# Out-degrees read from the edge counts in place of a histogram of sources, small compares batched by eight, constants made beside the staging of edges

**Profiler page.** One profiled execution on the slowest core, in us unless ns is written; L12 is line 12 of the kernel. 1 busy time (PEld: TensorE's weight loads), 2 busy tenths in 40 slices (PEclk: granted clock), 3 DMA queues, 4 the chain that ended last, 5 costly groups with the idle time before them and its releaser, 6 DMA issues. The chain is left out here.

```text
span 11478.7 us, 151268 instructions
## 1 busy us (share of the span) xinstructions
PE 9102.1 (79%) x46689; PEld 5683.2 (50%) x46690; DVE 5972.6 (52%) x17155; ACT 3312.4 (29%) x5853; POOL 3964.2 (35%) x3599
## 2 busy tenths in 40 slices
PE   6884477777766999998999997887887777778775
PEld 6774111111112444444444446776776666767664
DVE  6664699999982000002000007666666666666666
ACT  2221477777760000001000003222222222222223
POOL 4333300000000000000000005777777777777775
PEclk9999999999998999999999998999999999999997
DMA  1001233333344555545555544222222222222223
GB/s 36 0 0 30 79 143 149 157 157 154 143 158 165 204 202 201 202 171 197 201 202 203 202 167 136 76 76 74 76 76 76 74 76 75 77 75 76 76 75 94
DMA packets 576189, 1381.02 MB, mean 120 GB/s; under 512 B 193254, under 2 KB 331723, under 8 KB 569311
## 3 DMA queue, kind: packets, MB, share of 16 engines
q1 hardware_dynamic: 466446, 1159.20, 29.2%
q0 software_dynamic: 109440, 217.84, 7.2%
HBM read 1018.23 MB, written 358.46 MB: 120 GB/s over the span
## 5 line engine op out<-in xcount | busy, mean ns | idle before, releaser
L1482 POOL DMA_INDIRECT t_rows<-table,t_ends x3224 | 3340.1, 1036 | 1009.3 <-issue 961.7
L963 PE MATMUL c_sums<-c_a,c_parts 125*128 125x500 bf16 x15000 | 3191.9, 374 | 66.6 <-DVE c_parts L948 66.6
L963 PEld LDWEIGHTS c_sums<-c_a,c_parts 125*128 125x128 bf16 x15000 | 1439.0, 96 | 1818.9 <-DVE c_parts L948 75.7
L790 PE MATMUL a_sums<-a_key_hot,a_lo_hot 128*128 128x500 bf16 x5000 | 1494.5, 381 | 626.7 <-DVE a_key_hot L778 626.7
L1583 PE MATMUL t_sums<-t_hot,t_msg_ad 128*128 x8000 | 1255.5, 322 | 902.7 <-DVE t_hot L1671 902.6
L1012 POOL DMA_INDIRECT r_rows<-table,r_ends x16 | 15.9, 995 | 5490.0 <-DMA r_ends<-in_edges 5485.8
L802 ACT ACTIVATE a_a_sb<-a_sums 128x1000 bf16<-128x1000 f32 x1250 | 1642.5, 1314 | 479.4 <-PE a_sums L790 479.4
L1583 PEld LDWEIGHTS t_sums<-t_hot,t_msg_ad 128*128 128x128 f32 x8000 | 1159.5, 231 | 1230.6 <-issue 1230.6
L778 DVE TENSOR_SCALAR a_key_hot<-a_key_tab,key_t 128x500 bf16<-128x500 f16 x5000 | 1700.7, 340 | 0.0
L1019 DVE MEMSET degree_rest<- 128x99 f32 x2 | 0.3, 141 | 3060.9 <-PEq L899 3060.9
L777 DVE TENSOR_SCALAR a_lo_hot<-a_lo_tab,lo_t 128x125 bf16<-128x125 bf16 x5000 | 1251.7, 250 | 0.0
(11 more groups left out here) (212 smaller groups left out, 6905.6 us busy)
## 6 DMA issues: line engine op xcount, KB each, us to landing
c_a<-a_dram SPq DMA_DIRECT2D x500, 1250.0 KB, 5.5
a_dram<-a_a_sb SPq DMA_DIRECT2D x50, 6250.0 KB, 17.0
t_scal<-in_edge_attr SPq DMA_DIRECT2D x403, 256.0 KB
t_rows<-table,t_ends POOLq DMA_INDIRECT x3224
c_x<-table SPq DMA_DIRECT2D x20, 625.0 KB
t_ends<-in_edges SPq DMA_DIRECT2D x403, 8.0 KB
t_attrs<-in_edge_attr SPq DMA_DIRECT2D x403, 16.0 KB
table<-h_x SPq DMA_DIRECT2D x4, 1536.0 KB
```

Source lines behind the costliest of these rows:

```text
L790: mm = pe.matmul(sums[:, n % (2 * PAIRS), 0:WCOLS], lo_hot[:, slot], key_hot[:, slot], start=v == 0, stop=v == 1)
L963: mm = pe.matmul(sums[s % 2][:], parts[:, k, i * HCH + h], a_sb[0:LO, n % ASLOTS, :, h], start=i == 0 and h == 0 and k == 0, stop=i == NHC ...
L1482: pool.indirect_dma_start(out=rows[:, slot, t, :], out_offset=None, in_=table, in_offset=bass.IndirectOffsetOnAxis(ap=ends[:, slot, t:t + ...
```

**Timings so far.**

| | before |
|---|---|
| median of 3 runs | 11484.98 us (11482.68 to 11489.63) |
| profiled execution: its time, its span | 11480.53 us, 11478.7 us |
| PE busy | 9102.1 us (79%) |
| DVE busy | 5972.6 us (52%) |
| ACT busy | 3312.4 us (29%) |
| POOL busy | 3964.2 us (35%) |
| mean granted clock of TensorE | 0.952 of full speed |

**Computes.**

```python
deg_out = segment_sum(ones, src, num_segments=N)
deg_in = segment_sum(ones, dst, num_segments=N)
dout = maximum(deg_out, 1.0) ** (-0.5)
din = maximum(deg_in, 1.0) ** (-0.5)

def _gcn_conv(x, src, dst, dout, din, W, b):
    m = (x * dout[:, None])[src]
    agg = segment_sum(m, dst, num_segments=N)
    return agg * din[:, None] @ W + b

h = _gcn_conv(x, src, dst, dout, din, W1, b1)
h = _gcn_conv(h, src, dst, dout, din, W2, b2)
```

**Patch.**

`first_table` goes. The constants, the bounds of the groups and the node vector are made in `find_windows`. In `count_edges` VectorE makes the small operands of four windows (eight halves) with one compare of 8 x 126 elements, from values stored twice side by side; the large operands are made one by one as before. TensorE adds up the evicted counts over all windows with two matmuls a pair of windows, whose stationary operand is the identity, into one more PSUM bank; the ring of evictions has three pairs of banks, not four. The row of in-degrees, now row 126, is loaded block by block behind the stores. `count_degrees` sums it with 98 matmuls of one column. The new `source_degrees` takes the out-degrees from the summed counts, passes over edges that the counts did not take (one group where all were taken), and stores them. The first `convolve_counts` reads x, multiplies it by dout, and stores the scaled table from ScalarE's queue; `norm_degrees` loads and turns the out-degrees for the later stages.

```diff
-RING = 8
-PAIRS = 4
+COUNTED = LO + 1
+BATCH = 4
+RING = 2 * BATCH * 2
+PAIRS = 3
+LAG = 2
...
-def first_table(nc, c, w, x, src, dst_groups, node_vec, table, bounds_dram, base_dram):
...
+def find_windows(nc, c, w, edge_rows, marks, dst_groups, node_vec, bounds_dram, base_dram, lo_pair, key_t):
...
             def _(sp):
                 sp.dma_start(marks_i[:], marks.rearrange("(p c) k -> p c k", p=P)).then_inc(landed, 16)
+                bounds.load(sp)
+                sp.wait_ge(vec_cleared, 1)
...
+                consts.load(sp)
+                bounds.store(sp)
...
+                consts.make_iotas(pool)
...
+                consts.make_masks(dve)
+                bounds.work_out(dve)
+                consts.scale_weights(dve)
+                dve.wait_ge(vec_ready, 1)
+                dve.tensor_copy(c.node_vec[:], vec_turned[:, 0:NB])
...
-                    dve.scalar_tensor_tensor(lo_t[:, :, at], hi[:, b], float(-LO), src, ALU.mult, ALU.add)
+                    for k in range(2):
+                        dve.scalar_tensor_tensor(lo_pair[:, at, :, k].rearrange("p w v -> p v w"), hi[:, b], float(-LO),
+                                                 src, ALU.mult, ALU.add)
...
-                for n in range(NW):
-                    if n >= RING // 2:
-                        dve.wait_ge(hot_used, n - (RING // 2 - 1))
-                    for v in range(2):
-                        slot = n * 2 % RING + v
-                        dve.tensor_scalar(lo_hot[:, slot, 0:LO], lo_tab[:], lo_t[:, v, n:n + 1], None, ALU.is_equal)
-                        last = dve.tensor_scalar(key_hot[:, slot], key_tab[:], key_t[:, v, n:n + 1], None,
-                                                 ALU.is_equal)
-                    last.then_inc(hot_ready, 1)
+                dve.wait_ge(tables, 3)
+                halves = [P, 2 * BATCH, (LO + 1) // 2, 2]
+                for i in range(NW // BATCH):
+                    at = i % 2 * 2 * BATCH
+                    if i >= 2:
+                        dve.wait_ge(hot_used, (i - 1) * BATCH)
+                    dve.tensor_tensor(
+                        lo_hot[:, at:at + 2 * BATCH, 0:LO + 1].rearrange("p s (l k) -> p s l k", k=2),
+                        lo_tab[:].rearrange("p (l k) -> p l k", k=2)[:, None].to_broadcast(halves),
+                        lo_pair[:, i * BATCH:(i + 1) * BATCH].rearrange("p w v k -> p (w v) k")[:, :, None, :
+                                                                                                ].to_broadcast(halves),
+                        ALU.is_equal)
+                    for n in range(i * BATCH, (i + 1) * BATCH):
+                        for v in range(2):
+                            last = dve.tensor_scalar(key_hot[:, n * 2 % RING + v], key_tab[:], key_t[:, v, n:n + 1],
+                                                     None, ALU.is_equal)
+                        last.then_inc(hot_ready, 1)
+                dve.wait_ge(pair_summed, NW // 2)
+                dve.tensor_reduce(c.out_degree[:], over_d[:, 0:WCOLS].rearrange("p (h d) -> p h d", h=HI), AX.X, ALU.add)
             @block.tensor
             def _(pe):
-                for n in range(NW):
-                    pe.wait_ge(hot_ready, n + 1)
-                    if n % 2 == 0 and n >= 2 * PAIRS:
-                        pe.wait_ge(pair_kept, n // 2 - (PAIRS - 1))
-                    for v in range(2):
-                        slot = n * 2 % RING + v
-                        mm = pe.matmul(sums[:, n % (2 * PAIRS), 0:WCOLS], lo_hot[:, slot], key_hot[:, slot],
-                                       start=v == 0, stop=v == 1)
-                    mm.then_inc(hot_used, 1)
+                def sum_pair(n):
+                    b, at = divmod(n, pairs)
+                    pe.wait_ge(pair_kept, n + 1)
+                    for i in range(2):
+                        to = (at * 2 + i) * WIN
+                        mm = pe.matmul(over_d[:, 0:WCOLS], ident[:], a_sb[:, b % 2, :, to:to + WIN],
+                                       start=n == 0 and i == 0, stop=n == NW // 2 - 1 and i == 1)
+                    mm.then_inc(pair_summed, 1)
+                pe.wait_ge(tables, 2)
+                for n in range(NW // 2):
+                    for m in (2 * n, 2 * n + 1):
+                        pe.wait_ge(hot_ready, m + 1)
+                        if m % 2 == 0 and n >= PAIRS:
+                            pe.wait_ge(pair_kept, n - (PAIRS - 1))
+                        for v in range(2):
+                            slot = m * 2 % RING + v
+                            mm = pe.matmul(sums[:, m % (2 * PAIRS), 0:WCOLS], lo_hot[:, slot], key_hot[:, slot],
+                                           start=v == 0, stop=v == 1)
+                        mm.then_inc(hot_used, 1)
+                    if n >= LAG:
+                        sum_pair(n - LAG)
+                for n in range(NW // 2 - LAG, NW // 2):
+                    sum_pair(n)
...
+                def take_row(b):
+                    sp.wait_ge(stored[b % 2], b // 2 * 16 + 16)
+                    sp.dma_start(by_hi[:, b, :], a_dram[b // PART][b % PART][COUNTED].rearrange("(h d) -> h d", h=HI)
+                                 ).then_inc(rows_landed, 16)
                 for b in range(NBLK):
-                    sp.wait_ge(pair_kept, (b + 1) * BWIN // 2)
-                    sp.dma_start(a_dram[b // PART][b % PART], a_sb[:, b % 2].rearrange("p h d -> p (h d)")).then_inc(stored[b % 2], 16)
-def count_degrees(nc, c, a_dram, degree_dram):
+                    sp.wait_ge(pair_kept, (b + 1) * pairs)
+                    sp.dma_start(a_dram[b // PART][b % PART], a_sb[:, b % 2].rearrange("p h d -> p (h d)")
+                                 ).then_inc(stored[b % 2], 16)
+                    if b >= 1:
+                        take_row(b - 1)
+                take_row(NBLK - 1)
+                sp.wait_ge(rows_landed, 16 * NBLK)
...
+                for b in range(NB):
+                    n = P if b < NB - 1 else TAIL
+                    mm = pe.matmul(summed[0:n, b:b + 1], flat[:, b * P:b * P + n], one[0:HI, :],
+                                   start=True, stop=True)
+                mm.then_inc(summed_ready, 1)
...
+                        if scaled is not None:
+                            sp.wait_ge(kept[i % 2], i // 2 * 16)
...
-                    act.wait_ge(x_landed[i % 2], i // 2 * 16 + 16)
+                    if scaled is None:
+                        act.wait_ge(x_landed[i % 2], i // 2 * 16 + 16)
+                    else:
+                        act.wait_ge(ready[i % 2], i // 2 + 1)
+                        act.dma_start(scaled_by_lo[:, at, :], x[:, i % 2]).then_inc(kept[i % 2], 16)
...
+                    if scaled is not None:
+                        dve.tensor_tensor(x[:, i % 2], x[:, i % 2],
+                                          c.dout_lo[0:LO, at, None].to_broadcast([LO, HCH, D]), ALU.mult
+                                          ).then_inc(ready[i % 2], 1)
+                        dve.wait_ge(ready[i % 2], i // 2 + 1)
...
-        first_table(nc, c, w, x, src, dst_groups, node_vec, table_0, bounds_dram, base_dram)
-        with nc.sbuf_tensor("lo_t", [P, 2, WG * P], F32) as lo_t, nc.sbuf_tensor("key_t", [P, 2, WG * P], F32) as key_t:
-            find_windows(nc, c, edge_rows, marks, lo_t, key_t)
-            count_edges(nc, c, lo_t, key_t, a_dram)
-        count_degrees(nc, c, a_dram, degree_dram)
+        with nc.sbuf_tensor("by_hi", [HI, NBLK, BLK], BF16) as by_hi:
+            with nc.sbuf_tensor("lo_pair", [P, WG * P, 2, 2], BF16) as lo_pair, \
+                    nc.sbuf_tensor("key_t", [P, 2, WG * P], F32) as key_t:
+                find_windows(nc, c, w, edge_rows, marks, dst_groups, node_vec, bounds_dram, base_dram, lo_pair, key_t)
+                count_edges(nc, c, lo_pair, key_t, a_dram, by_hi)
+            count_degrees(nc, c, by_hi)
+        source_degrees(nc, c, edges, degree_dram)
         with nc.sbuf_tensor("acc_0", [D, NB + 1, P], F32) as acc:
             with nc.sbuf_tensor("degree_rest", [P, NB + 1], F32) as degree_rest:
-                convolve_counts(nc, c, "c1", table_0, a_dram, acc)
+                convolve_counts(nc, c, "c1", x, a_dram, acc, table_0)
                 convolve_rest(nc, c, "r1", table_0, edges, acc, degree_rest)
-                norm_degrees(nc, c, degree_rest)
+                norm_degrees(nc, c, degree_rest, degree_dram)
```

More of the change, by code:

```diff
@@ L563, in find_windows @@
-def find_windows(nc, c, edge_rows, marks, lo_t, key_t):
-    ctx = ExitStack()
-    with ctx:
-        def sb(n, shape, dt=F32):
-            return ctx.enter_context(nc.sbuf_tensor("w_" + n, shape, dt))
         def sem(n):
@@ L577, in sem, with sb @@
             return c.past_semaphores[-1]
+        near_landed = sem("near_landed")
+        staged_landed = [sem(f"staged{j}") for j in range(4)]
+        consts = Constants(nc, ctx, c, w)
```

(173 more changed lines are left out.)

261 lines of the change are left out of this document (31 added, 230 removed).

**Estimate beforehand.** Gathers were to pace edge staging, and VectorE, ScalarE and TensorE, nearly level, the counting. 11485 - 990 (histogram) - 335 (counting) + 10 (stages behind) = 10170 us, range 10070 to 10430.

**Effect.** Run time went down by 11.5%.

The changed kernel takes 10170.93 us, median of 8 runs (10166.16 to 10174.79), against 11487.45 us before (8 runs, 11482.68 to 11489.63): a ratio of 0.8854, 95% interval 0.8845 to 0.8864. It is faster by 1317 us.

What follows compares the result with a forecast made beforehand.

Steps and rivals of the forecast that it cites:

- the stage with the histogram of sources: First stretch, 0 to 1016 us, with the scaled table: it goes, 990 us saved; called the surest term.
- some 26 us had been kept back for the start: Start of the kernel: with constants, bounds and node vector moved beside edge staging, it still costs some 25 us.
- The counting of edges: Counting over 2500 windows, 2113 us: 1.42 us a pair instead of 1.69, 1775 us in all, 335 us saved.
- three engines being nearly level: Counting, per pair of windows: VectorE 1.34 us, ScalarE's eviction 1.31, TensorE 1.28; so 1.42 taken.
- The batched compare: VectorE in the counting: one compare of 1008 elements for four windows takes about 0.6 us.
- at 0.21 us each 1.28 us: TensorE in the counting: two identity matmuls of 500 columns beside four others, 1.28 us a pair.
- The allowance above 1.34 us: Counting: 1.42 us a pair taken instead of VectorE's 1.34, because three engines are nearly level.
- The danger that the prediction named: Identity matmuls over runs of five cost 0.9 us each; counting 3300 us, kernel near 11690; little weight, slower 0.04.
- The stages behind the counting: Degree reduction goes; 98 tiny matmuls, source degrees and a longer first convolution come: no gain, 10 us lost.
- 3 us more in each of ten chunks: First convolution: also scaling x and storing the table adds about 3 us in each of ten chunks.
- The total of 10170 us: Whole kernel: 11485 - 990 - 335 + 10 = 10170 us; chance of faster 0.95.

**Why the prediction was right.**

**The main cause is that the stage with the histogram of sources went: 1021 of the 1305 us between the two traces.** The prediction put it at 990 us; the counting starts 1021 us earlier, at 270 instead of 1291 us. Run with 6 of its 30 rounds, the kernel before took 10727 us instead of 11484, 31.5 us a round, at that rate 946 us for all. The constants, bounds and weights that were moved into the staging of edges cost next to nothing there, since the gathers set its pace: staging took 1291 - 1016 = 275 us before, and 270 us now with all of them in it. VectorE's work there rose from 74 to 104 us, yet it still waited 132 us for gathered edges (159 before). The term was too small by 31 us: some 26 us had been kept back for the start, and the staging became 5 us shorter.

**The counting of edges was to go from 1.69 to 1.42 us for a pair of windows, three engines being nearly level; it went to 1.455.** The saving is 290 us, not 335 (2113 less the predicted 1775 is 338; the prediction rounded it). The batched compare did what was expected: the next instruction starts 0.60 us after it. With the compares made one by one again, and all else kept, the kernel took 10473 us and the pair 1.69 us, so batching is worth 302 us. The step that was mis-sized is "at 0.21 us each 1.28 us" for TensorE: the four matmuls of one-hot tiles take 0.21 us each, the two with the identity 0.30, so that TensorE, the engine without idle time now, needs 0.85 + 0.60 = 1.45 us and not 1.28. The allowance above 1.34 us was meant for three engines getting in each other's way. They don't: with the identity multiplied with adjacent elements the pair takes 1.334 us, just VectorE's eight large compares and one small one for two pairs, with VectorE busy all the time and ScalarE 97% of it; and with half of each eviction left out it stays at 1.455. So the 0.08 us that were allowed and the 0.12 us that came have different causes; that they are close is luck.

**The danger that the prediction named was that the matmuls over runs of five would cost 0.9 us each, as the histogram's strided operands suggested.** The cause named there is real, its size is not: 0.30 us a matmul, 152 us in all (10169 us with runs of five out of an idle tile, 10017 us with adjacent elements), not 1500 us. The price came from a row that does not show it alone: in the histogram the weights were strided too, and their loads occupied 602.7 us in 2640, 0.23 us each, as long as the matmuls:

```profile
L541 PEld LDWEIGHTS h_counts<-h_one_lo,h_one_hi 125*98 125x98 bf16 x2640 | 602.7, 266 | 226.5 <-DVE h_one_lo L482 226.5
```

Which of the two held those matmuls was not separated. The Trainium skill, page "SBUF — State Buffer", section "Specifications (TRN2)", says that SBUF is read in lines of 16 bytes, that a line needs two or more hits for the full rate, and that each crossing to a new line costs something. The runs agree with it in direction: 0.30 us a matmul over runs of five against 0.21 us over adjacent elements. The page gives no size. If only a line with a single hit costs, and one column more (both assumed), an estimate: of the eight places where a run of five can start in a line, two leave a single element in one of its lines, some 5% more; the trace shows 43% more (0.30 against 0.21 us), so this reading does not give the size.

**The stages behind the counting were set against each other, with 10 us lost.** That they nearly cancel was right, -65 + 65 us for the stretch up to the convolution and the convolution itself, but both terms were larger than thought. Between the last count and the first matmul of the convolution 55 us remain of 120, since the loading of the counted rows behind the end (35 us) and the reduction of the degrees (48 us) are gone; the matmuls and source degrees in their place take 19 us. The first span of the convolution, which now scales x and stores the table, was put at 3 us more in each of ten chunks and took 7.1 us more. With two buffers the loads waited 48.4 us for stores. With a third buffer for x that wait is gone, but the kernel still took 10161 us and the chunk 14.7 us instead of 16.3: 2.56 MB a chunk, 174 GB/s, against 1.92 MB in 9.2 us, 209 GB/s, before the change. Three us a chunk is about what the added 0.64 MB alone would cost at the old rate (an estimate from these numbers); a lower rate and a wait had no place in the term. Its sign was right, its size was not.

**The total of 10170 us agrees with 10170.93 us partly by luck.** The saving was put 31 us too low at the start and 45 us too high in the counting; the 10 us of loss behind it did not come; and further back 6 us were lost on balance, among them 20 us more up to the end of a second convolution that the diff does not touch. In the traces that makes 1305 us saved where 1315 were forecast; the medians differ by 1317.

**What to carry to other kernels.**

Take the costs of instructions that follow each other from the difference of their starts, stretch by stretch, and add them up for every engine, including the cheap one: once VectorE was relieved, TensorE with its added matmuls set the period, and 152 us lay in the layout of one operand. A matmul's moving operand in short runs with gaps has a price of its own; where the same sums can be taken over adjacent elements, that comes first. Work that only has to be done sometime (constants, bounds) is close to free beside a stage that waits for gathers, but a store put into a stage whose loads set the pace is not. Removing a wait shows what stood behind it: 48 us of waiting went and 14 us came back. And a price taken from another instruction holds only if nothing else could have set it there.

**What the hardware showed that was not expected.**

A matmul of 128 x 128 by 500 columns of bf16 takes 0.21 us with adjacent columns and 0.30 us with runs of five, whether the runs are 250 or 26 elements apart, and whether or not the tile is being written. Both distances leave a remainder of 4 bytes modulo 16, so how the length of a run and its alignment share in the cost was not separated. The mean in the profile's row (375 and 466 ns) overstates both; the difference of 91 ns is right.

A bf16 compare with broadcast operands in pairs of two elements ran at 683 ns for 1008 elements (0.60 us to the next start), about as fast for an element as the histogram's with runs of 22 (1.61 us for 2816). An f32 one of 1024 elements takes 1276 ns. The Trainium skill, page "VectorE: DVE Perf Modes", section "Mode 2×_1P — pack two bf16 into one 32-bit read", says that two-source operations on 16-bit data with step one give two elements a cycle. The trace agrees, although the runs are of two elements here: 1808 elements more (2816 against 1008) took 0.93 us more, about 0.5 ns each, where the f32 compare takes 1.2 ns an element with its fixed part in it.

In the second convolution, which the change does not touch, the chunks of the first span take 10.7 us in the kernel after (first line, nine intervals from 3917.9 to 4014.5) and 9.2 us before (second line, from the trace of before):

```profile
L898 DVE TENSOR_TENSOR c_rest<-c_x,c_parts x10: 1491/1492/1493, 3917.9 to 4014.5; 125x1280 f32<-125x1280 f32 x10
```

```profile
L944 DVE TENSOR_TENSOR c_rest<-c_x,c_parts x10: 1491/1492/1493, 5225.8 to 5308.4; 125x1280 f32<-125x1280 f32 x10
```

Three other kernels with the change (adjacent elements, single compares, three buffers) have 10.7 us too, and the kernel before with the short histogram has 9.2, so it comes with the change and not with the run. SyncE's issue of a load of counts takes 10.3 us there instead of 8.7. That is some 14 of the 20 us lost in that stretch; whether the placement of the tensors or something else does it stays open.
